# The softmax sums of an attention block: copied by ScalarE and laid out by a small DMA, in place of a VectorE block transposition

**Profiler page.** How to read it: one execution, slowest core, us unless ns; L and a number is a source line. 1 busy time by engine, 2 the same in 40 slices (tenths; PEclk the granted TensorE clock), 3 DMA queues, 4 the chain that set the end, 5 groups by cost and what they waited for, 6 DMA issues and landing times.

```text
span 506.4 us, 8693 instructions
## 1 busy us (share of the span) xinstructions
PE 485.2 (96%) x2740; PEld 367.6 (73%) x2740; DVE 448.9 (89%) x956; ACT 245.2 (48%) x396; POOL 86.1 (17%) x80
## 2 busy tenths in 40 slices
PE   6999999998789999999999999999999999999996
PEld 6879899997566565555565555655588979999995
DVE  6689889989889989999999999999856789899987
ACT  3374444444766565545564655544401274444442
POOL 1233425390121000000000000000000033435310
PEclk9999999999999999999999999999999999999999
DMA  7932111000000000000000000000220002111002
GB/s 250 421 119 64 41 41 41 0 2 1 1 0 1 1 1 1 1 0 0 0 0 0 0 0 0 0 1 2 83 63 21 2 21 63 41 41 41 0 1 84
DMA packets 8520, 18.41 MB, mean 36 GB/s; under 512 B 1072, under 2 KB 2096, under 8 KB 8368
## 3 DMA queue, kind: packets, MB, share of 16 engines
q1 hardware_dynamic: 7776, 17.04, 9.6%
q10 hardware_dynamic: 720, 1.07, 0.6%
HBM read 17.06 MB, written 1.05 MB: 36 GB/s over the span
## 4 chain that ended last, share of the span: by engine, by line
PE 57%; DVE 28%; issue 10%; ACT 3%; DVEq 2%; DMA 1%; ACTq 0%
PE ps L249 15%; PE ps L251 14%; PE ps L250 14%; PE ps L676 6%; DVE psum_acc L1179 5%; PE ps L564 4%; DVE q_lo L1146 3%; DVE x L1026 3%; DVE qu L1140 2%; DVE pr L1160 2%; PE ps L572 2%; DVE pr L1156 1%; DVE rs L1123 1%; PE ps L541 1%; DVE psum_acc L1176 1%
## 5 line engine op out<-in xcount | busy, mean ns | idle before, releaser
L809 ACT ACTIVATE pr<-ps 128x1024 f32<-128x1024 f32 (+1 forms) x96 | 77.1, 812 | 92.0 <-PE ps L251 91.3
L1026 DVE SCALAR_TENSOR_TENSOR x<-ps,g_now,x 128x256 f32<-128x256 f32 x256 | 106.0, 476 | 14.9 <-PE ps L251 14.7
L335 POOL TENSOR_TENSOR w_hi<-w_raw,ones 128x512 fp32r<-128x512 f32 x28 | 29.7, 1061 | 341.7 <-DVE g L1011 265.6
L249 PE MATMUL ps<-w_hi,m_hi 128*128 128x256 f32 x288 | 82.4, 286 | 3.5 <-DVE m_lo L966 3.3
L250 PE MATMUL ps<-w_lo,m_hi 128*128 128x256 f32 x288 | 81.5, 283 | 0.0
L251 PE MATMUL ps<-w_hi,m_lo 128*128 128x256 f32 x288 | 81.4, 283 | 0.0
L564 PE MATMUL ps<-pr,vv 128*64 128x512 f32 (+3 forms) x384 | 73.9, 500 | 3.8 <-DVE pr L1160 2.6
L731 ACT ACTIVATE mm<-ps 128x512 f32<-128x512 f32 x72 | 43.1, 598 | 63.0 <-PE ps L251 59.2
L737 ACT CAST m_hi<-mm 128x512 fp32r<-128x512 f32 x72 | 44.7, 621 | 54.2 <-PE ps L251 53.8
L966 DVE TENSOR_TENSOR m_lo<-mm,m_hi 128x512 fp32r<-128x512 f32 x72 | 65.2, 906 | 6.1 <-ACT m_hi L737 5.3
L249 PE MATMUL ps<-q_hi,kk_hi 128*128 128x512 f32 (+2 forms) x160 | 64.4, 402 | 1.9 <-DVE q_lo L1146 1.2
(11 more groups left out here) (120 smaller groups left out, 745.4 us busy)
## 6 DMA issues: line engine op xcount, KB each, us to landing
w_raw<-in_ffn SPq DMA_DIRECT2D x34, 256.0 KB, 2.6
wo<-in_wo SPq DMA_DIRECT2D x1, 2048.0 KB, 13.2
out<-x SPq DMA_DIRECT2D x8, 128.0 KB, 1.8
x<-in_x ACTq DMA_DIRECT2D x2, 256.0 KB, 4.4
x<-in_x SPq DMA_DIRECT2D x2, 256.0 KB, 4.2
w_raw<-in_ffn ACTq DMA_DIRECT2D x2, 256.0 KB, 4.0
uq<-in_uq SPq DMA_DIRECT2D x1, 512.0 KB, 5.4
uk<-in_uk SPq DMA_DIRECT2D x1, 512.0 KB, 6.1
```

What stands on the lines that cost most here:

```text
L249: nc.tensor.matmul(o, ah, bh, start=start, stop=False, skip_group_check=True)
L335: nc.gpsimd.tensor_tensor(w_hi[:, slot, :], w_raw[:, slot, :], ones[:, 0:1].to_broadcast([P, EW]), ALU.mult).then_inc(w_cut[f], 1)
L809: nc.scalar.activation(pr[:, s % NPB, :, 0:w], scores_of(s), ACT.Exp, scale=SCALE).then_inc(exp_done, 1)
L1026: nc.vector.scalar_tensor_tensor(out=x[:, t, :], in0=unit_out(m, b), scalar=0.5 if j is None else g_now[:, t, j:j + 1], in1=x[:, t, :], op ...
```

**Timings so far.**

| what | before |
|---|---|
| median of 3 runs | 509.99 us |
| the profiled execution's own time | 508.42 us |
| its span | 506.4 us |
| PE busy | 485.2 us (96%) |
| VectorE (DVE) busy | 448.9 us (89%) |
| ScalarE (ACT) busy | 245.2 us (48%) |
| first block transposition (L1184), first and last start | 167.5 and 368.5 us |
| the chain that ended last, by engine | PE 57%, DVE 28%, issue 10%, ACT 3% |
| DMA out<-x, 128 KB each, issue to landing | 1.8 us median |

**Reference program.**

```
scores  = einsum('bhqd,bhkd->bhqk', q, k), clipped to +-80
scores  = where(causal, scores, -inf)
weights = softmax(scores / sqrt(192), axis=-1)
attn    = einsum('bhqk,bhkd->bhqd', weights, v)
```

**Patch.** ScalarE copies the sums out of PSUM into zT, permuted within each partition, and a DMA of the SyncE queue reads 4 of the 128 partitions (2 KB each) and writes them as 16 numbers into each of 128 partitions of a new tile zc. The reciprocal reads zc. Reciprocal, second transposition and normalisation are placed one to two slots later. TensorE waits for the copy where it waited for the transposition. The last of the 16 sums keeps the transposition.

```diff
+        zc = sb("zc", [P, HALF // BT])
...
+            def gather_sums(z):
+
+                sp.wait_ge(z_copied, z + 1)
+                zs = zT[:].rearrange("p a b -> p (a b)")
+                sp.dma_start(zc[:], zs[0:P:BT, :]).then_inc(z_gathered, 16)
+
+            gather_sums(0)
+            with sp.Fori(0, 2 * NP - 2) as i:
+                gather_sums(i + 1)
...
                     if s == 0 and not first:
-                        pe.wait_ge(zT_ready, 2 * p - 1)
+                        pe.wait_ge(z_copied, 2 * p - 1)
                     if s == KB and not first:
-                        pe.wait_ge(zT_ready, 2 * p)
+                        pe.wait_ge(z_copied, 2 * p)
...
+                def copy_sums(z, out, first):
+
+                    sc.wait_ge(z_done, z + 1)
+                    if not first:
+                        sc.wait_ge(rzT_ready, z)
+                    nc.scalar.copy(zT[:].rearrange("p a b -> p (a b)").rearrange("p (i j) -> p j i", i=BT),
+                                   out.rearrange("p (j i) -> p j i", i=BT)
+                                   ).then_inc(z_copied, 1)
...
+                    if s == 4 and not first:
+                        copy_sums(2 * p - 1, sums_ps[1], False)
+                    if s == 8:
+                        copy_sums(2 * p, sums_ps[0], first)
...
-                def invert(z):
-                    ve.wait_ge(zT_ready, z + 1)
-                    nc.vector.reciprocal(rzT[:], zT[:, :, 0]).then_inc(rzT_ready, 1)
+                def invert(z, turned=False):
+                    if turned:
+                        ve.wait_ge(zT_ready, 1)
+                        nc.vector.reciprocal(rzT[:], zT[:, :, 0]).then_inc(rzT_ready, 1)
+                    else:
+                        ve.wait_ge(z_gathered, 16 * z + 16)
+                        nc.vector.reciprocal(rzT[:], zc[:]).then_inc(rzT_ready, 1)
...
-                    if s == 4 and not first:
-                        turn(2 * p - 1, sums_ps[1])
-                    if s == 9:
-                        turn(2 * p, sums_ps[0])
...
-                    if s == 4 and not first:
+                    if s == 6 and not first:
                         invert(2 * p - 1)
-                    if s == 9:
+                    if s == 10:
                         invert(2 * p)
-                    if s == 5 and not first:
+                    if s == 6 and not first:
                         turn_back(2 * p - 1)
-                    if s == 10:
+                    if s == (11 if more else 10):
                         turn_back(2 * p)
-                    if s == 6 and not first:
+                    if s == 7 and not first:
                         normalise(p - 1, 2 * p - 1, 1)
...
-                invert(2 * NP - 1)
+                invert(2 * NP - 1, True)
```

More of the change, by code:

```diff
@@ L241, in build @@
         z_done, zT_ready, rzT_ready, rzb_ready = sem("z_done"), sem("zT_ready"), sem("rzT_ready"), sem("rzb_ready")
+        z_copied, z_gathered = sem("z_copied"), sem("z_gathered")
         proj_o, x_attn = sem("proj_o"), sem("x_attn")
```

**Outcome.** About level: a run takes 0.49% less time than it did.

The kernel with the change takes a median of 507.31 us in 20 runs (505.35 to 510.17); the kernel before, run beside it, 509.98 us in 20 runs (508.32 to 511.42). The ratio is 0.9951, 95% interval [0.9938, 0.9964]: 2.7 us faster, 0.5%.

The account below looks back on a forecast made before the run. VectorE's order was taken to set the attention loop's pace, with TensorE's work capping the gain at 1 to 1.3 us a pair; over some 7 pairs, 7 to 9 us, less a little for ties: 510 becomes 503 us, 8 in 10 between 498 and 509.

Parts of the forecast that it names:

- VectorE set the pace of the loop: Attention loop: VectorE, busy 117.2 of 120 us, sets the pace by its order, with TensorE close behind.
- its two transpositions a pair lay on the path: Attention loop: moving transpositions of 0.716 us off VectorE saves 1.4 us of work and up to 0.9 us waiting a pair.
- TensorE has 25.5 us of work in a pair: Attention loop: matmuls counted at the spacing of their starts give some 25.5 us of work in a 27.6 us pair.
- 1 to 1.3 us a pair can be gained: Attention loop: VectorE could give back about 2 us a pair, but TensorE's own work stops the gain at 1 to 1.3.
- a busy TensorE overstates its work: Attention loop: TensorE's 117.3 us busy of 120 is too high a reading, since ends of matmuls are modelled.
- ScalarE has room for two copies of 0.58 us: Attention loop: ScalarE, busy 69.9 of 120 us, can take two copies a pair, about 0.58 us each.
- tie, perhaps 0.1 us lost: First copy of a pair ends just when TensorE begins the values needing its bank, costing perhaps 0.1 us.
- the DMA lands in 2 to 2.5 us: Transfer of the copied sums: lands some 2 to 2.5 us after issue, estimated from the 1.8 us of output stores.
- VectorE seldom waits for it: Before the reciprocals: each stands about 4 us behind the copy, so VectorE should seldom wait for the DMA.
- The strongest way to the other side: DMA takes 5 us or more, VectorE waits over 2 us a pair before both reciprocals, about 515 us; slower: chance 0.10.

**Why the prediction was right or wrong.**

The change gained 2.7 us where 7 were forecast, because TensorE itself needs 26.80 us for a pair of heads. In the attention loop of the kernel before a pair of heads took 27.6 us; with VectorE relieved it takes 26.97 us, with TensorE busy for 110.00 of 110 us. In the profiled executions the kernel was 4.6 us ahead at the first softmax sums of the last pair, and the last pair gave back 1.8 us.

- **That VectorE set the pace of the loop, and that its two transpositions a pair lay on the path: right.** Without them, a pair became 0.66 us shorter, VectorE's share of the chain of waits fell from 28% to 10%, and VectorE waits for exponentials where it had waited for sums.
- **That TensorE has 25.5 us of work in a pair, so that 1 to 1.3 us a pair can be gained: wrong, and this is the step that failed.** The floor, the shortest time of a pair with these matmuls, is 26.80 us, and the gain was 0.66 us a pair. Three kernels showed it, each also with the last of the 15 copied sums left to VectorE. With ScalarE's copy made without its permutation a pair took 26.80 us. With the normalising multiplications left out of seven pairs, 1.37 us of VectorE's work a pair, it stayed at 26.98 us. With 0.69 us of matmuls left out it fell by 0.68 us. The sum did not follow from its own terms either: 27.6 less 25.5 us leaves 2.1 us, and no row stood behind the step from there to 1 to 1.3 us. A count at the common spacing of starts, 0.23 us for 512 columns, is too low where TensorE changes between scores and values or sums. The first of a group of scores takes 0.34 us, in the kernel after:

```profile
251.88 0.50 PE L251 MATMUL ps<-q_hi,kk_hi 128*128 128x512 f32 x1
...
252.22 0.40 PE L252 MATMUL ps<-q_lo,kk_hi 128*128 128x512 f32 x1
```

  The change the other way takes longer too: from the last scores to the values it is 0.32 us (262.22 to 262.54 us). There are six changes each way in a pair, so an estimate from these spacings is some 1.2 us, most of the 1.3 us between 25.5 and 26.80. The trace of before had the floor on show: its second pair, from 176.99 to 203.79 us, took 26.80 us. In this window of the kernel before, which holds its first half, TensorE was busy all the time and VectorE had time to spare (PE, PEld, DVE, ACT busy):

```profile
160.00:190.00 30.00, 30.00 (x146) 18.03 (x145) 27.44 (x50) 17.84 (x29) 0.00 (x0) 1.00 0.01 2
```

  The prediction's reading that a busy TensorE overstates its work was right in direction and wrong in size: with the change a pair showed TensorE busy for all of 26.97 us, 0.17 us over the floor. The Trainium skill, "Perfetto Trace Analysis", section "Identifying the Most-Contended Engine", says that matmul busy time is a poor measure of how close TensorE is to its peak, and that its headroom is to be judged by the share of peak arithmetic and the busy share of weight loads. Weight loads were busy for 66 of 110 us in the kernel after, and yet leaving out matmuls shortened a pair by as much as they took; here the measurement decides for matmul busy time over that of weight loads.
- **That ScalarE has room for two copies of 0.58 us: right in effect, wrong in size.** Its write in steps of 64 bytes takes 1.06 us; the same copy written in a row took 0.58 us. ScalarE could bear it, but TensorE waits for one of the two copies, 0.17 us a pair. Of the "tie, perhaps 0.1 us lost" the mechanism was right. The kernel that writes in a row took 1.6 us less in all. The Trainium skill, "SBUF — State Buffer", section "Door 1: The DMA port swizzle", says that consecutive accesses within one 16-byte line of the memory go at full speed and that each step to a new line pays; the two copies agree with it in direction.
- **That the DMA lands in 2 to 2.5 us and that VectorE seldom waits for it: right for the pairs that have a next one.** VectorE does not wait for it there at all. In the last pair, where the chain shows it, it took 1.79 us from the end of the copy. The strongest way to the other side, a DMA of 5 us, did not come about.
- **What the prediction left out: the last pair.** It prepares no queries, so its slots are shorter and the DMA is no longer covered. VectorE stands 2.05 us before one reciprocal; the masks behind it come late, and TensorE waits 0.48 us for the copy and 1.66 us for the last mask, where before it waited 0.53 us. With the change put into the last pair alone the kernel was slower than before, ratio 1.0022 [1.0005, 1.0039], and the stretch from the first sums to the output projection took 17.66 us in place of 15.82; with the last pair as before and the change in all others it took 15.82 us again. In that kernel the time itself, ratio 0.9926 [0.9895, 0.9956], cannot be told from that of the whole change, 0.9951 [0.9938, 0.9964].

The sum closes for the two profiled executions. The 4.6 us come for the most part from 0.66 us in each pair of the steady loop and from a wait of 1.19 us of TensorE for VectorE before the first values of the last pair, which is gone. Then 1.8 us were lost in the last pair; 1.7 us were lost in the output projection, where TensorE's clock fell to part of its speed after the wait of 1.66 us; and the second feed-forward, in which TensorE waited 0.5 us for VectorE in place of 1.0, won 0.6 us back. That leaves 1.7 us, the difference of their spans (506.4 and 504.7 us). The medians differ by 2.7 us and the fastest runs by 3.0 us (508.32 and 505.35). That 4.6 less 1.8 comes near both is no proof that the clock has no part in the medians: both kernels have executions with a lower clock, and whether the change makes them more frequent stays open.

**What to carry to other kernels.**

When two engines are both nearly full, look for a stretch of the trace in which one of them has time to spare: the loop's period in that stretch is the floor that relief of that engine can reach, and here it was better than a count of instructions. A DMA in place of an instruction stays hidden only where enough other work stands between its issue and its use; check the last round of a loop by itself, since it lacks the work for the next one. And where an engine executes in order, what waits for the DMA must not stand ahead of what another engine needs.

**What the runs showed of the hardware.**

- ScalarE's copy of 128x512 float numbers from PSUM took 0.58 us written in a row and 1.06 us written in steps of 64 bytes.
- A DMA of 8 KB within the chip's SBUF, out of 4 partitions into 128, took 1.79 us from the end of the copy to its landing, at the one place where the chain shows it; stores of 128 KB took a median of 1.8 us from issue to landing.
- After the same wait of 1.66 us TensorE's clock fell in one profiled execution (0.66 in the window from 360 to 365 us) and stayed at 1.00 in another.
- Going from values (weights of 128x64) to scores (128x128) the first matmul of 512 columns took 0.34 us from start to start, the next ones 0.23 us.
